# A graph attention layer and an LSTM on one core: transfers, matmuls and exponentials in another order

### What does this kernel compute?

```python
def _L0_gnn_ref(x, edge_index, W, att_src, att_dst, bias):
    h = (x @ W).reshape(N, HEADS, HEAD_DIM)
    a_src = jnp.einsum('nhd,hd->nh', h, att_src)
    a_dst = jnp.einsum('nhd,hd->nh', h, att_dst)
    e = jax.nn.leaky_relu(a_src[src] + a_dst[dst], NEG_SLOPE)
    m = jax.ops.segment_max(e, dst, num_segments=N)
    e = jnp.exp(e - m[dst])
    denom = jax.ops.segment_sum(e, dst, num_segments=N)
    msg = (e / denom[dst])[:, :, None] * h[src]
    return jax.ops.segment_sum(msg, dst, num_segments=N).reshape(N, 256) + bias
...
x = x + _L0_gnn_ref(_layernorm(x, axis=-1), edge_index, ...)
x = x + _L0_ffn_ref(_layernorm(x, axis=-1)[None], ...)[0]   # one LSTM over the 3,125 nodes
```

### Which lines change?

SyncE's step no longer ends with the store of the sums of block `i` and the load of the next. The store comes in the next step, behind the next edges and block numbers, and the load behind the finished nodes' loads. TensorE expands the maxima ahead of the third group of sums, not behind it. In the last step ScalarE takes the exponentials behind two of four groups of one-hot rows, and VectorE scales the first group of messages ahead of the addition to the sums.

```diff
@@ SyncE
                 def step(i, m, k):
                     edges(i + 3, m + 3)
                     numbers(i + 3, m + 3)
                     if m > 0:
+                        acc_out(i - 1, m - 1)
                         fin_store(i - 1, (m + 5) % 2)
                     fin_load(i, m)
+                    if m > 0:
+                        acc_load(i, m)
                     state_out(i + 1, m + 1)
                     state_in(i + 2, m + 2)
-                    acc_out(i, m)
-                    acc_load(i + 1, m + 1)
 
                 def finale(i, m, k):
                     u = i + 1
+                    acc_out(i - 1, m - 1)
                     fin_load(i, m)
+                    acc_load(i, m)
                     acc_out(i, m)
                     x_load(u, 2)
                     acc_load(u, m + 1)
@@ ScalarE
                 def finale(i, m, k):
                     u = i + 1
-                    for g in range(GROUPS):
+                    for g in range(GROUPS // 2):
                         whole_part(u, m + 1, g)
                     weights(u, m + 1)
+                    for g in range(GROUPS // 2, GROUPS):
+                        whole_part(u, m + 1, g)
                     shrinkage(u, m + 1)
                     messages(u, m + 1)
@@ TensorE, step
                     add_up(i, m, 1)
+                    expand(i + 1, m + 1)
                     add_up(i, m, 2)
-                    expand(i + 1, m + 1)
                     add_up(i, m, 3)
@@ VectorE, finale
                     weights(u, m + 1)
+                    messages(u, m + 1, 0)
                     grow_sum(i, m)
-                    messages(u, m + 1, 0)
                     messages(u, m + 1, 1)
```

### Where does the old version spend its time?

The page is one execution under the profiler, slowest core; times in us unless marked ns, Lnnn a source line. Parts: engine busy times, 40 slices in busy tenths (PEclk is TensorE's granted clock), DMA queues, the critical chain, the costliest instruction groups (busy, mean ns, idle before and its releaser), DMA issues. The chain is left out here.

```text
span 915.2 us, 31448 instructions
## 1 busy us (share of the span) xinstructions
PE 732.1 (80%) x10691; PEld 642.2 (70%) x10691; DVE 707.7 (77%) x2164; ACT 532.7 (58%) x1508; POOL 407.9 (45%) x448
## 2 busy tenths in 40 slices
PE   6852467778687887768877978787999999999997
PEld 4641356667576776556666757666999999999957
DVE  5756487878778787778787878774788888888876
ACT  2440245554444456455444446546888888888893
POOL 2037777777777777777777776401000000000000
PEclk9975678888879999888788979999999999999999
DMA  7795455555555555555555555411000000000004
GB/s 184 236 213 125 125 141 148 151 145 145 143 144 155 150 141 148 143 144 151 139 152 147 145 147 139 108 46 30 10 21 17 17 17 19 13 17 17 6 3 141
DMA packets 78764, 98.00 MB, mean 107 GB/s; under 512 B 23804, under 2 KB 65341, under 8 KB 78653
## 3 DMA queue, kind: packets, MB, share of 16 engines
q0 software_dynamic: 19968, 56.26, 24.1%
q1 hardware_dynamic: 56116, 38.22, 15.7%
q10 hardware_dynamic: 2570, 2.34, 0.9%
HBM read 79.27 MB, written 17.49 MB: 106 GB/s over the span
## 5 line engine op out<-in xcount | busy, mean ns | idle before, releaser
L543 POOL DMA_INDIRECT work<-node_table,src_p x416 | 398.8, 959 | 178.8 <-issue 124.6
L808 PE MATMUL bank<-work 128*128 128x260 f32 x832 | 248.8, 458 | 2.4 <-DVE work L1079 2.2
L1606 PE MATMUL bank<-h,w 128*128 128x62 f16 (+2 forms) x7168 | 226.5, 193 | 5.5 <-DVE h L1829 4.0
L1606 PEld LDWEIGHTS bank<-h,w 128*128 128x128 f16 x7168 | 223.0, 98 | 9.1 <-issue 6.4
L808 PEld LDWEIGHTS bank<-work 128*128 128x128 f32 x832 | 184.9, 231 | 38.8 <-DVE work L1079 2.6
L627 ACT ACTIVATE shrink<-dm 128x4 f32<-128x4 f32 x26 | 5.3, 205 | 187.2 <-DVE acc L1086 168.8
L1590 POOL MEMSET arena<- 128x2 f32 x1 | 0.1, 101 | 240.3 <-DVE arena L1918 240.3
L640 ACT ACTIVATE work<-work,prob_a 128x65 f32<-128x65 f32 x416 | 102.5, 367 | 3.4 <-issue 3.3
L834 PE MATMUL bank<-yT,wihT 128*128 128x125 f32 x800 | 98.5, 277 | 1.5 <-ACT yT L652 0.9
L1079 DVE TENSOR_TENSOR work<-work,bank 128x1040 f32<-128x1040 f32 x78 | 97.6, 1254 | 2.2 <-ACT bank L631 2.2
L834 PEld LDWEIGHTS bank<-yT,wihT 128*128 128x128 f32 x800 | 95.0, 192 | 3.2 <-issue 1.9
(11 more groups left out here) (250 smaller groups left out, 1068.5 us busy)
## 6 DMA issues: line engine op xcount, KB each, us to landing
work<-node_table,src_p POOLq DMA_INDIRECT x416
done_acc<-node_acc SPq DMA_DIRECT2D x27, 127.0 KB
acc<-node_acc SPq DMA_DIRECT2D x26, 130.0 KB
node_acc<-acc SPq DMA_DIRECT2D x26, 130.0 KB
xf<-in_x SPq DMA_DIRECT2D x27, 125.0 KB
x_new<-xf SPq DMA_DIRECT2D x27, 125.0 KB
node_acc<-arena SPq DMA_DIRECT2D x5, 568.8 KB
arena<-in_x SPq DMA_DIRECT2D x5, 560.0 KB
```

The costliest lines, as they stand in the source:

```text
L543: pool.indirect_dma_start(out=gath[t][:, i, :], out_offset=None, in_=table, in_offset=bass.IndirectOffsetOnAxis(src_p[t][:, i:i + 1], 0)). ...
L808: last = pe.matmul(agg_p, onehot[:, i, :], gath[m % 3][:, i, 0:MSG], start=(i == 0), stop=(i == TILES - 1))
L1606: last = pe.matmul(dest[:, s - slots[0], ca:cb], w16[:, wpart, kk, 128 * m:128 * m + 128], h16[q][:, part, kk, ca:cb], start=False, stop=f ...
```

### How long did it take before?

| what | value |
|---|---|
| time, median of 3 (lowest to highest) | 917.13 us (912.34 to 917.64) |
| profiled execution, its own time | 917.15 us |
| its span | 915.2 us |
| mean granted clock of TensorE | 0.891 |
| SyncE's queue, waits of `acc_load` for the stored sums | 51.2 us in 25 times |
| SyncE's queue, waits of `state_in` for the stored maxima | 74.9 us in 25 times |
| VectorE, waits of `logits` for gathers, 100 to 540 us | 19.9 us in 7 times, the longest 12.0 |

### Faster or slower?

Change in run time: -0.51%.

The changed kernel takes 911.57 us (median of 20, 908.15 to 914.9) against 915.57 us for the kernel before (median of 20, 911.07 to 921.93). The ratio is 0.9949, 95% interval 0.9933 to 0.9964: 4.7 us faster, 3.3 to 6.1. Each later comparison ran the kernel before anew, with medians of 913.1 and 913.4 us. The profiled execution took 911.04 us with a span of 909.0 us.

A forecast was written before the change was run, and what follows sets the result against it. GpSimd's gathers were taken to bind the kernel up to about 584 us. Gains of 4.2 + 1.5 + 1.6 = 7.3 us took 917.1 to about 909.8 us, set at 909.5 for slightly freer gathers; range 904 to 914 us.

The forecast's parts named there:

- In the loop it brings nothing by itself; VectorE will wait for the gathers instead: In the loop up to about 584 us: no gain, gathers keep their 20 us per block and VectorE waits for them.
- SyncE's late edges and its wait for the stored sums go: In the loop: TensorE's 20 us of waits for edges go; SyncE's 2 us per step for stored sums is covered.
- The expansion ahead of the third sums helps VectorE: In the loop: expansion no longer stands behind 2 us of third sums, so VectorE's 14 us wait for expanded maxima goes.
- A lag of 4.2 us goes: After the last gather at 584.1 us: data estimated 2.5 us later, logits read only at 590.84 us; 4.2 us gained.
- 1.5 us more because the last gathers wait less for sums: At the end of the gathers: perhaps 1.5 us more gained, as the last gathers no longer wait for sums.
- 1.6 us in the last step: In the last step: TensorE's last sums start at 603.4 us, not behind the first messages at 605.0 us; 1.6 us gained.
- what lies behind the gain was taken as untouched: Behind the last step: the recurrence was said to be untouched, with no term in the sum.
- The sum of 7.3 us: Whole kernel: gains of 4.2 us of lag, 1.5 us of gathers and 1.6 us in the last step added up.
- The way to a slower kernel: In each of 26 steps: sums loaded late, 1 us wait, half hidden, giving 930 us; slower by over 1%: chance 0.04.

### Why the change gained 4.7 us and no more

**The main cause.** GpSimd's gathers set the pace of the middle stage, 16 per block at 1.25 us each, 20.0 us. SyncE's new order shortened what all the other engines need per block from 19.8 to 18.5 us, and the gathers hide that. This is shown: with 14 of 16 gathers per block, so that they no longer bind, the kernel before took 904.3 us and the changed one 867.5 us, 36.8 us apart. With all gathers they are 4.7 us apart. The other 32 us stay hidden behind the gathers; 23.1 us of them are seen as waiting, since VectorE's wait for gathered rows between 100 and 540 us rose from 19.9 to 43.0 us. What came through is the end of the stage: the work that is left once the gathers have ended.

**"In the loop it brings nothing by itself; VectorE will wait for the gathers instead"**: right, as above.

**"SyncE's late edges and its wait for the stored sums go"**: right. TensorE's 19.9 us of waits for the edges are gone, and SyncE's 51.2 us of waits for stored sums are 0.3 us. With SyncE's order as the only part of the change, and 14 of 16 gathers, 35.1 of the 36.8 us are there already. So SyncE's chain of transfers, with its waits, had set the step of the other engines.

**"The expansion ahead of the third sums helps VectorE"**: it was named as one of the two stalls removed, and no gain of time by it is shown. With 14 of 16 gathers, once the edges come in time, the step is 18.54 us without it and 18.53 us with it. With all gathers, the change without it was 3.1 us faster than the kernel before (1.1 to 5.1), which overlaps the 4.7 us of the whole change. What does come with it is clock: TensorE's mean granted clock over the span was 0.883 without it (12 executions) and 0.893 with it (20). No time is shown to follow from that.

**"A lag of 4.2 us goes"**: right in kind, a little large. The logits of the last block were read 6.7 us after the gathers' end and are now read 3.2 us after it: 3.5 us. The data takes 3.2 us to land and not the 2.5 us that I estimated. The lag of the old order is itself not fixed: in the kernel in which only the last step was changed it was 8.1 us. With SyncE's new order it was 2.9 to 3.3 us in three traces.

**"1.5 us more because the last gathers wait less for sums"**: not shown. The gathers took 527.3 us in the profiled execution before and 523.6 us after, but a kernel with the loop of before, in which only the last step was changed, needed 524.1 us. Most of that difference is between executions and not of the change. Part of it is one stall in the trace of before, in the last blocks, in which two gathers stood 2.1 us longer than the usual 0.30 us:

```profile
562.88 0.94 POOL L543 DMA_INDIRECT work<-node_table,src_p  x1 [0.88 <-PE bank L808]
565.68 0.94 POOL L543 DMA_INDIRECT work<-node_table,src_p  x1 [1.86 <-issue]
```

The first waits for sums. In the last blocks no other trace with all gathers has such a stall, and one of these traces has the loop of before.

**"1.6 us in the last step"**: right. The stretch between the last two sums went from 11.46 to 9.80 us. It is 9.81 us in both other kernels with all gathers and these two edits, and 11.46 us with SyncE's order alone.

**The step that failed: what lies behind the gain was taken as untouched.** The sum of 7.3 us had no term for TensorE's clock. In the windows of the kernel before, and then of the kernel after (first the stretch and its length, then busy times, then PEclk, the granted clock, then DMA), the last block, the last sums and the projections look like this:

```profile
590.80:603.00 12.20, 9.69 (x73) 7.39 (x72) 8.47 (x29) 8.57 (x26) 0.00 (x0) 1.00 0.13 32
603.00:614.80 11.80, 9.37 (x34) 7.35 (x34) 9.71 (x27) 6.52 (x23) 0.00 (x0) 0.86 0.20 56
614.80:635.10 20.30, 16.46 (x138) 15.47 (x138) 7.90 (x33) 11.65 (x37) 0.70 (x4) 1.00 0.13 40
```

```profile
583.00:595.40 12.40, 10.44 (x66) 7.87 (x66) 9.63 (x28) 6.99 (x19) 0.00 (x0) 0.86 0.09 28
595.40:605.70 10.30, 7.68 (x34) 6.20 (x34) 8.61 (x26) 6.29 (x21) 0.00 (x0) 1.00 0.22 64
605.70:627.20 21.50, 18.10 (x138) 17.11 (x138) 7.80 (x31) 11.57 (x36) 0.64 (x4) 0.92 0.13 38
```

Part of each stretch below 1.00 ran at 1.2 GHz and not at 2.4. Both kernels have such a part, but in the kernel before it fell into the last sums, where it cost nothing: that stretch is 11.46 us at 0.86, and 11.46 us too with SyncE's order alone, at 0.99. After the change it fell into the last block and the projections. TensorE had stood idle ahead of that last block for the gathered logits, as it had not before. First the kernel before, then the one after:

```profile
591.39 0.27 PE L771 MATMUL bank<-ident,slog 128*64 128x128 f32 x1
...
593.23 2.02 PE L808 MATMUL bank<-work 128*128 128x260 f32 x8
...
595.99 2.00 PE L808 MATMUL bank<-work 128*128 128x260 f32 x8
```

```profile
583.40 0.27 PE L777 MATMUL bank<-ident,slog 128*64 128x128 f32 x1 [1.99 <-DVE slog L1031]
...
585.43 2.78 PE L814 MATMUL bank<-work 128*128 128x260 f32 x8
...
588.48 2.72 PE L814 MATMUL bank<-work 128*128 128x260 f32 x8
```

The two groups of sums took 2.78 and 2.72 us, where they had taken 2.02 and 2.00 before. The block's stretch grew by 0.3 us and the projections' by 1.3 us: 1.6 us given back. By the Trainium skill, "TensorE: Matmul & The Clock Gate", section "Part 1: The HAM clock gate (the "warmup" mystery)", the lower level is the default and activity releases the higher one; a TensorE that waits for gathers ahead of the block and then gets 0.86 agrees with it.

All eight traces side by side (times in us; one trace each, and the last row holds three):

| kernel | TensorE idle ahead of the last block, for its logits | last block: clock, time | last sum to LSTM: clock, time |
|---|---|---|---|
| before | none | 1.00, 12.1 | 1.00, 20.7 |
| last step's edits alone | none | 1.00, 12.1 | 0.92, 22.6 |
| the whole change | 1.99 | 0.86, 12.4 | 0.92, 22.0 |
| SyncE's order alone | 2.42 | 0.75, 13.5 | 0.85, 22.7 |
| the change without the expansion | 3.92 | 0.77, 13.4 | 1.00, 21.0 |
| the three with 14 of 16 gathers | none | 1.00, 12.1 | 1.00, 20.8 to 21.1 |

In the last block the lower clock comes with TensorE's wait for the last gathers, in all eight, and that wait is what the change leaves there. It took back 0.3 us, and 1.3 and 1.4 us in the two related kernels. The lower clock in the projections follows none of the edits: the last step's edits alone have it, and the change without the expansion does not. That its 1.3 us are the change's doing is not shown, and its cause stays open. With SyncE's order alone 3.4 us were given back in both places together, as much as the lag had brought, and that kernel measured 1.0 us faster (-1.0 to 3.0).

The terms that the traces bear out, 3.5 us of lag and 1.7 us of last step less 1.6 us at the lower clock, make 3.6 us, or 4.9 us if the projections' 1.3 us are left out as chance; the measured 4.7 us (3.3 to 6.1) holds both. Against the forecast gain of 7.3 us, 1.5 us of gathers are missing, 0.7 us of lag, and what the clock took.

The time itself, 911.6 us, came out only 2.1 us above my 909.5, and that is partly luck. I subtracted from 917.1 us, the median of three executions; 20 gave 915.6. From there the same subtraction gives 908.0 us, 3.6 us too low.

**The way to a slower kernel** that I gave, sums loaded too late for their use, did not happen: over all traces VectorE waits for that load once, 0.2 us.

### What carries over to other kernels?

Before you price the removal of stalls, find the one engine that hardly ever waits for others in the stage: here GpSimd, with no more than 0.3 us ahead of any gather between 100 and 540 us. A cut elsewhere is then worth the lag behind that engine at the stage's end, not the stall times the number of steps. To learn what such a cut is really worth, take some of the binding work away in both versions: an eighth of the gathers left out turned a difference of 4.7 us into 36.8 us, and the parts could be told apart there in a few executions, where with all gathers they could not. And the next change here is to the gathers, with 1.5 us per block now free elsewhere.

### What I had not expected of the hardware

In these traces engines that catch up with the one that binds them slow themselves down. In the three kernels with all gathers in which TensorE stood 2.0 to 3.9 us for the last gathers' logits, its granted clock in the last block was 0.75 to 0.86, and in the five others 1.00. Groups of eight matmul instructions of the sums went from 2.0 us to between 2.7 and 3.8 us. Where the low stretch falls also matters: 0.86 in the last sums of the kernel before cost nothing. So a term of a few microseconds on TensorE depends on what stands ahead of it.

The same loop also differs between executions by more than these terms: the 416 gathers took 527.3 us in the kernel before and 524.1 us in another kernel with the same loop, and the longest single gather lasted 3.07 us in the first, where the median is 0.946 us.
